# Three bf16 head groups in two passes over the query halves, with the first half's feed-forward part inside the second pass

## The chip, the cores and the metric

The kernel runs on all 8 cores of one Trainium2 chip, the same program on each core with its own data. The metric is the device time of the slowest core in microseconds (us). A profile is one execution, recorded on its slowest core. PE is TensorE, PEld its weight loads, DVE is VectorE, ACT is ScalarE, POOL is GpSimd, and SP is the engine that issues most DMAs.

## What is computed

One pre-norm transformer block in float32: 4 sequences of 1024 rows with 128 channels, 16 heads of 8 channels. Queries and keys are the normalised rows times one weight per channel, and the values are the normalised rows themselves.

```python
x = x + attention(layernorm(x))          # softmax over 1024 keys, 16 heads
h = bitlinear(layernorm(x), w_fc) + gate * (f @ v.T @ fast_b.T @ u.T)   # f = layernorm(x), 512 hidden
r = maximum(h, 0)
x = x + bitlinear(r * r, w_proj)         # ternary weights times a scale per row
```

## The kernel before

Each core owns 512 query rows (4 tiles of 128) of one sequence and reads all 1024 of its rows as keys. The heads lie in four groups of four. Group 0 takes its scores in float32, and groups 1 to 3 take them in bf16 with each number split into several bf16 parts. SP's DMAs put those parts into place (`KT`, `QT`).

The attention is one loop over 64 units (`UNITS`). A unit is one key tile and 1024 columns of scores: two heads by 512 queries in a wide unit, or four heads by 256 queries in a narrow one. For each unit ScalarE computes one Exp of 128x1024 from PSUM into the tile `E` (L423). The order of the work on TensorE is written out by hand. At each odd unit n it waits until Exp n is done, issues the scores of two later units (`score`, L565; at most three units ahead), then whatever `other_work(n)` puts at that place, and then the value products of units n-1 and n (`pv`, L585), which add up in one PSUM bank, `o_bank`. Two units at one odd n are called a pair below.

In the kernel before, units 0 to 15 are group 0, units 16 to 31 group 1 and units 32 to 47 group 2, all wide, so each takes all 512 queries. Units 48 to 55 are group 3 with the first 256 queries and units 56 to 63 group 3 with the last 256, both narrow. Groups 0 to 2 add up together in `o_bank` and leave it in one evacuation by VectorE (`evacuate`, L933), and each half of group 3 leaves in one of its own. `transpose_output` (L592) turns the result, and `add_attention` (L943 to L956) divides by the denominators and adds to `centred` and to `X`.

`other_work` holds the transposes of the two feed-forward weights at n = 33 and 41 (`W_AT`, L602), the output transposes at n = 49 and 57 (`OUT_AT`), the feed-forward transpose of the first query half at 59 (`FFN_T_AT`, L609) and half of its hidden layer at 61 (`FFN_H_AT`, L613). The other half of that hidden layer, its projection (L616), and all of the second half's feed-forward part come after the loop: evacuation, output transpose, `add_attention`, transpose of `centred`, copy to `fT` (L433), four hidden chunks (L613), Relu on ScalarE (L436), a product on VectorE (L1023), projection (L616), `y` (L1000), store (L323). All uses of the PSUM bank `aux_ps` go in turn: `take_aux` waits for the reader of the use before.

Of the kernel before, what the change touches and what calls it, by code (L numbers as in the profile page):

```python
# [48 lines left out]
VALUES_AT = [VALUES * g for g in range(GROUPS - 1)] + [0]  # L49
# [39 lines left out]
OUT_AT = [49, 57]  # L89
W_AT = [33, 41]  # L90
FFN_T_AT = 59
FFN_H_AT = 61
# [3 lines left out]
def build(nc, x_in, rot, ent, fast_b, w_fc, w_proj, u_in, v_in, gate, out):  # L96
    with ExitStack() as ctx:
# [20 lines left out]
        ffn_ps = aux_ps[:, 0:QW]  # L118

# [6 lines left out]
        late_h, late_p = bank(2), [b[:, 0:P] for b in (aux_ps, o_bank)]  # L126
# [74 lines left out]
        projected = sb("projected", [P, QT_TILES, C])  # L201
# [52 lines left out]
        s_late_relu, s_late_relu2 = sem("s_late_relu"), sem("s_late_relu2")  # L254
# [3 lines left out]
        s_scaled = sem("s_ffn_projected_scaled")  # L258
# [35 lines left out]
        @block.sync  # L294
        def _(sp):
            load_rows(sp, 0)
            for column, src in ((rot_c, rot), (ent_c, ent)):
                sp.dma_start(column[:, :], src.rearrange("h (d o) -> (h d) o", o=1)).then_inc(s_wr, 16)
            sp.dma_start(fb_sb[:, :], fast_b).then_inc(s_fbu, 16)
            sp.dma_start(u_sb[:, :, :], u_in.rearrange("(t p) r -> p t r", p=P)).then_inc(s_fbu, 16)  # L300
            sp.dma_start(v_sb[:, :], v_in).then_inc(s_lw, 16)
            sp.dma_start(gate_c[:, :], gate.rearrange("(a b) -> a b", a=1).to_broadcast([RANK, 1])).then_inc(s_lw, 16)
            sp.dma_start(wfc[:, :, :], w_fc.rearrange("(t p) c -> p t c", p=P)).then_inc(s_w, 16)
            sp.dma_start(wpj[:, :], w_proj).then_inc(s_w, 16)

# [12 lines left out]
            move(KT, KS, range(2 * GP, PAIRS))  # L318
            move(QT, QS, range(2 * GP, PAIRS))
            for i in range(QN):  # L320
                sp.wait_ge(s_y[i], 1)
# [7 lines left out]
        def _(pool):  # L329
# [46 lines left out]
            for i, (w, cols, above, below) in enumerate(layers):  # L376
# [3 lines left out]
                for step, (o, x, z, op) in enumerate(((above, above, below, ALU.subtract), (below, above, w, ALU.subtract),  # L380
# [5 lines left out]
            pool.wait_ge(s_scaled, QT_TILES)  # L386
            nc.gpsimd.tensor_tensor(out=y[:, 0:QT_TILES, :], in0=projected[:, :, :], in1=X[:, 0:QT_TILES, :],  # L387
                                    op=ALU.add).then_inc(s_y[0], 1)


        @block.scalar
        def _(act):
# [34 lines left out]
            second = slice(HC // 2, HC)  # L427
            act.wait_ge(s_fc, 2)
            nc.scalar.activation(relu[:, 0, second, :].rearrange("p c n -> p (c n)"), late_h, ACT.Relu).then_inc(s_late_relu, 1)  # L429
            act.wait_ge(s_late_relu, 1)  # L430
            nc.scalar.activation(relu2[:, 0, second, :], relu[:, 0, second, :], ACT.Square).then_inc(s_late_relu2, 1)
            act.wait_ge(s_fT, 2)
            nc.scalar.copy(fT[:, 1, :], tail_t).then_inc(s_fTc, 1)  # L433
            for c in range(HC):
                act.wait_ge(s_fc, 2 + c + 1)
                nc.scalar.activation(relu[:, 1, c, :], tail_h[c], ACT.Relu).then_inc(s_tail_relu, 1)  # L436

            act.wait_ge(s_finv, 1)
            act.wait_ge(s_fp, 1)
            for t in range(QT_TILES):  # L440
                nc.scalar.activation(projected[:, t, :], late_p[t], ACT.Copy,  # L441
                                     scale=finv[:, t:t + 1]).then_inc(s_scaled, 1)
# [3 lines left out]
        def _(pe):  # L446
# [171 lines left out]
            def hidden_half(i, ps):  # L618

                pe.wait_ge(s_fTc, 1)  # L620
                for j in range(HC // 2):
                    last = hidden(0, HC // 2 * i + j, ps[:, QW * j:QW * (j + 1)])
                last.then_inc(s_fc, 1)

            def other_work(n):
# [25 lines left out]
            for n, (G, jt, _) in enumerate(UNITS):  # L651
# [10 lines left out]
                if n % 2 == 1:  # L662
# [16 lines left out]
            ffn_transpose(1, tail_t)  # L679
            pe.wait_ge(s_late_relu2, 1)  # L680
            for c in range(HC // 2, HC):
                for t in range(QT_TILES):
                    last = project(0, t, c, late_p[t])
            last.then_inc(s_fp, 1)
# [3 lines left out]
            for c in range(HC):  # L688
                pe.wait_ge(s_relu2, 1 + c + 1)
# [24 lines left out]
        def _(dve):  # L714
# [220 lines left out]
            def add_attention(r, ps=aux_ps):  # L935
# [5 lines left out]
                dens = outputs[:, :, :, 0:VALUES * n].rearrange("p t h (g v) -> p (t h) g v", v=VALUES)[:, :, :, D:VALUES]  # L941
# [5 lines left out]
                for i, g in enumerate(groups):  # L947
                    for slots, channels in pieces(g, att, where):
                        last = nc.vector.tensor_tensor(
                            out=channels, in0=outputs[:, :, slots, VALUES * i:VALUES * i + D],  # L950
                            in1=rden[:, 0:nt, slots, i:i + 1].to_broadcast([P, nt, channels.shape[2], D]), op=ALU.mult)
                last.then_inc(s_att, 1)
                dve.wait_ge(s_att, r + 1)
                cols = slice(0, C) if r == 0 else LAST_CHANNELS
                for rows, done in ((centred, c_add if r == 0 else s_fn), (X, c_add)):
# [33 lines left out]
            def hidden_relu():  # L989
                half = slice(0, HC // 2)  # L990
                dve.wait_ge(s_fc, 1)
                nc.vector.tensor_scalar(relu[:, 0, half, :].rearrange("p c n -> p (c n)"), aux_ps, 0.0, None, ALU.max).then_inc(s_relu, 1)
                dve.wait_ge(s_relu, 1)
                nc.vector.tensor_tensor(out=relu2[:, 0, half, :], in0=relu[:, 0, half, :], in1=relu[:, 0, half, :],
                                        op=ALU.mult).then_inc(s_relu2, 1)

            def last_output(t):
                dve.wait_ge(s_fp, 2 + t)
                rows = QT_TILES + t
                return nc.vector.scalar_tensor_tensor(out=y[:, rows, :], in0=tail_p[t], scalar=finv[:, rows:rows + 1],  # L1000
                                                      in1=X[:, rows, :], op0=ALU.mult, op1=ALU.add)
# [3 lines left out]
            weight_masks()  # L1005
            centre_weights()
            copy_weights(0)
            copy_weights(1)
            evacuate(0)
            add_attention(0)  # L1010
# [5 lines left out]
            hidden_relu()  # L1016
            evacuate(2)
            add_attention(2, tail_att)
# [5 lines left out]
            dve.wait_ge(s_finv, QN)  # L1024
            for t in range(QT_TILES):
                last = last_output(t)
            last.then_inc(s_y[1], 1)

# [28 lines left out]
```

## Time and profile before

| what | before |
|---|---|
| median of three runs | 92.0 us (91.95 to 92.88) |
| the profiled execution | 92.0 us |
| its span, from the first to the last instruction | 90.3 us |
| PE busy | 78.7 us (87%) |
| ACT busy | 71.7 us (79%) |
| DVE busy | 41.5 us (46%) |
| chain that ended last | ACT 53%, PE 39% of the span |

The span is what the trace shows. The 1.7 us by which the execution is longer lie around it.

### The profile page before, as it was taken

To read this page: it belongs to the slowest core of one execution; us is meant where nothing else is said; L and a number is where in the kernel's file an instruction comes from. 1 tells how busy PE (TensorE), PEld (TensorE's weight loads), DVE (VectorE), ACT (ScalarE), POOL (GpSimd) and SP (SyncE) were. 2 spreads that over 40 slices of the span, in tenths; PEclk is the share of its full clock that TensorE was granted. 3 is DMA by queue.
4 is the path that set the end of the run, shared out by engine and by line. 5 is a ranking of instruction groups with operands and counts; after the bars stand their busy time and mean duration, and the time that the engine had idled before them with its cause. 6 is when DMAs were issued, how large, how long until landed. Compare 5 with 4: busy or idle time off the path is not lost.

```text
span 90.3 us, 1632 instructions; the slowest of 8 cores (88.9 to 90.3 us)
## 1 busy us (share of the span) xinstructions
PE 78.7 (87%) x636; PEld 29.3 (32%) x636; DVE 41.5 (46%) x120; ACT 71.7 (79%) x85; POOL 22.7 (25%) x40
## 2 busy tenths in 40 slices
PE   3999694999999987888889898899899999999960
PEld 1336263122222211121112211132255444568950
DVE  4497769999789508600000030030067035557450
ACT  4955816827888889999999999999999999707620
POOL 5866039800004999960000000000000000000030
PEclk9999999759999999999999999999999999999999
DMA  1655000003978897400000000000000000000003
GB/s 29 204 115 143 0 0 11 0 7 40 140 173 143 122 172 179 81 0 11 0 0 0 0 0 0 0 7 0 0 0 7 0 0 0 0 0 7 0 0 116
DMA packets 3898, 3.85 MB, mean 43 GB/s; under 512 B 1184, under 2 KB 2736, under 8 KB 3888
## 3 DMA queue, kind: packets, MB, share of 16 engines
q1 hardware_dynamic: 3744, 3.45, 19.3%
q10 hardware_dynamic: 144, 0.26, 1.0%
q8 instruction: 7, 0.11, 0.5%
q14 instruction: 3, 0.02, 0.1%
HBM read 1.09 MB, written 0.26 MB: 15 GB/s over the span
## 4 chain that ended last, share of the span: by engine, by line
ACT 53%; PE 39%; DVE 2%; issue 2%; DVEq 0%
ACT E L423 52%; PE psum L495 11%; PE psum L585 7%; PE psum L450 7%; PE psum L613 4%; PE psum L616 4%; PE psum L565 2%; PE psum L510 1%; PE psum L609 1%; ACT XT L407 1%; PE psum L592 1%; PE psum L466 1%; DVE warm L716 1%; PE psum L501 1%; DVE Q L806 1%
## 5 line engine op out<-in xcount | busy, mean ns | idle before, releaser
L423 ACT ACTIVATE E<-psum 128x1024 f32<-128x1024 f32 x62 | 57.8, 1087 | 4.1 <-PE psum L495 4.1
L585 PE MATMUL psum<-E,V 128*32 128x512 f32 (+1 forms) x320 | 35.4, 528 | 0.0
L565 PE MATMUL psum<-QT,KT 64*128 64x512 bf16 (+1 forms) x128 | 14.8, 324 | 4.3 <-ACT E L423 4.3
L565 PEld LDWEIGHTS psum<-QT,KT 64*128 64x128 bf16 x128 | 5.0, 93 | 23.5 <-ACT E L423 22.9
L387 POOL TENSOR_TENSOR y<-projected,X 128x256 f32<-128x256 f32 x1 | 0.7, 726 | 46.7 <-ACT projected L441 46.7
L585 PEld LDWEIGHTS psum<-E,V 128*32 128x32 f32 x320 | 7.4, 109 | 14.8 <-issue 9.5
L987 DVE COPY W<-psum 128x512 f32<-128x512 f32 x2 | 1.4, 692 | 21.2 <-PE psum L602 21.2
L495 PE MATMUL psum<-Q_with_shift,K 32*128 32x512 f32 x56 | 8.5, 680 | 2.0 <-ACT E L423 1.5
L450 PE MATMUL psum<-warm 128*128 128x512 bf16 x21 | 7.6, 517 | 1.5 <-DVE warm L716 1.5
L933 DVE COPY o_sb<-psum 128x256 f32<-128x256 f32 (+1 forms) x3 | 1.5, 513 | 9.2 <-PE psum L585 9.2
L382 POOL TENSOR_TENSOR w_above<-w_above,w_below 128x512 f32<-128x512 f32 x2 | 2.9, 1459 | 10.7 <-DVE w_below L925 10.7
L495 PEld LDWEIGHTS psum<-Q_with_shift,K 32*128 32x128 f32 x56 | 2.4, 200 | 8.3 <-ACT E L423 8.3
L616 PE MATMUL psum<-W,relu 128*128 128x128 f32 x32 | 4.2, 278 | 0.0
L613 PE MATMUL psum<-fT,W 128*128 128x256 f32 x16 | 4.2, 392 | 0.0
L450 PEld LDWEIGHTS psum<-warm 128*128 128x128 bf16 x21 | 2.5, 125 | 5.0 <-issue 3.3
L616 PEld LDWEIGHTS psum<-W,relu 128*128 128x128 f32 x32 | 3.9, 191 | 0.2
L367 POOL COPY V<-XN 128x128 f32<-128x128 f32 (+1 forms) x6 | 2.6, 484 | 4.6 <-DVE shift_all L823 4.6
L423 ACT ACTIVATE E<-psum,shift_all 128x1024 f32<-128x1024 f32 x2 | 2.1, 1110 | 1.8 <-PE psum L648 1.8
L968 DVE TENSOR_TENSOR w_fc<-w_fc,low_rank 128x512 f32<-128x512 f32 x1 | 1.7, 1743 | 3.6 <-POOL w_fc L384 3.6
L613 PEld LDWEIGHTS psum<-fT,W 128*128 128x128 f32 x16 | 2.8, 190 | 0.9 <-issue 0.6
L353 POOL TENSOR_TENSOR rstd<-var,neg_half 128x2 f32<-128x2 f32 x4 | 2.7, 700 | 1.1 <-DVE var L736 1.1
L429 ACT ACTIVATE relu<-psum 128x512 f32<-128x512 f32 x1 | 0.6, 598 | 2.9 <-PE psum L613 2.9
(126 smaller groups left out, 81.6 us busy)
## 6 DMA issues: line engine op xcount, KB each, us to landing
KT<-KS SPq DMA_DIRECT2D x6, 256.0 KB, 4.7
QT<-QS SPq DMA_DIRECT2D x6, 128.0 KB, 4.3
X<-in_x ACTq DMA_DIRECT2D x1, 256.0 KB, 3.5
X<-in_x SPq DMA_DIRECT2D x1, 256.0 KB, 3.3
w_fc<-in_L_ffn_w_fc SPq DMA_DIRECT2D x1, 256.0 KB, 3.7
w_proj<-in_L_ffn_w_proj SPq DMA_DIRECT2D x1, 256.0 KB, 4.6
out<-y SPq DMA_DIRECT2D x2, 128.0 KB, 2.0
u_sb<-in_L_ffn_u SPq DMA_DIRECT2D x1, 32.0 KB, 4.6
```

What stands on the lines that cost most here:

```text
L353: nc.gpsimd.tensor_tensor(out=rstd[:, tiles], in0=var[:, tiles], in1=neg_half[:, 0:STEP], op=ALU.pow).then_inc(s_rstd, 1)
L367: last = nc.gpsimd.tensor_copy(V[:, :, HG * g:HG * (g + 1), :][:, :, slots, at:at + D], channels)
L382: nc.gpsimd.tensor_tensor(out=o, in0=x, in1=z, op=op).then_inc(s_step, 1)
L423: nc.scalar.activation(E[:, n % SLOTS, :, :].rearrange("p k n -> p (k n)"), psum[:, HALF * first:HALF * (first + BANKS)], ACT.Exp, bias=sh ...
L450: nc.tensor.matmul(ps, warm[:, 0:P], warm[:, :], start=True, stop=True)
L495: last = nc.tensor.matmul(score_bank(n, bk), K0[rows, P * jt:P * (jt + 1)], queries[rows, :], start=True, stop=True, tile_position=(QUAD_R ...
L565: last = nc.tensor.matmul(score_bank(n, bk)[:, width * i:width * (i + 1)], KT[rows, x, P * jt:P * (jt + 1)], QT[rows, x, P * tiles[0]:P * ...
L585: last = nc.tensor.matmul(o_bank[VW * h:VW * (h + 1), columns], V[:, jt, HG * g + h, :], E[:, n % SLOTS, bk, width * i:width * (i + 1)], s ...
L613: return nc.tensor.matmul(ps, W1[:, P * c:P * (c + 1)], fT[:, f, :], start=True, stop=True)
L616: return nc.tensor.matmul(ps, relu2[:, f, c, P * t:P * (t + 1)], W2[:, c, :], start=c == 0, stop=c == HC - 1)
L933: nc.vector.tensor_copy(o_sb[r % 2][:, 0:width], o_bank[:, P * tiles[0]:P * tiles[0] + width]).then_inc(s_ev, 1)
L968: wc.link(nc.vector.tensor_tensor(out=wfc[:, :, :], in0=wfc[:, :, :], in1=low_rank[:, :, :], op=ALU.add))
```

## The change

The order of the groups becomes group 0 for all 512 queries (units 0 to 15), groups 1, 2, 3 for the first 256 queries (units 16 to 39), and groups 1, 2, 3 for the last 256 (units 40 to 63). All units from 16 on are narrow. The count of units and the size of an Exp stay as they were.

There are four evacuations in place of three: group 0 alone, groups 1 to 3 of the first half, groups 1 and 2 of the second half, group 3 of the second half. A value product that starts a new result waits for the evacuation of the one before it. The whole feed-forward part of the first half and its store now lie in the loop over the second half: the transpose at n = 43, the four hidden chunks at n = 45, 47, 49 and 51, the projections of the two tiles at n = 53 and 59. Relu and square of the first half go from halves on VectorE and ScalarE to four chunks on VectorE, and the first half's `y` goes from ScalarE and POOL to VectorE. The weight transposes move to n = 25 and 29, the output transposes to n = 19, 41 and 57. After the loop only the second half's work is left. The value products of unit 62 are issued as soon as its Exp is done, ahead of unit 63's.

```diff
-OUTPUTS = [(0, ALL), (1, ALL), (2, ALL), (3, PASSES[0]), (3, PASSES[1])]
-RESULTS = [(range(GROUPS - 1), ALL, len(OUTPUTS) - 1 - QN)]
-RESULTS += [([GROUPS - 1], tiles, len(OUTPUTS) - QN + f) for f, tiles in enumerate(PASSES)]
+OUTPUTS = [(0, ALL)] + [(g, tiles) for tiles in PASSES for g in range(1, GROUPS)]
+RESULTS = [([0], ALL, 0), (range(1, GROUPS), PASSES[0], GROUPS - 1), (range(1, GROUPS - 1), PASSES[1], 2 * GROUPS - 3),
+           ([GROUPS - 1], PASSES[1], 2 * GROUPS - 2)]
-OUT_AT = [49, 57]
-W_AT = [33, 41]
-FFN_T_AT = 59
-FFN_H_AT = 61
+W_AT = [25, 29]
+OUT_AT = [19, 41, 57]
+FFN_T_AT = 43
+FFN_H_AT = [45, 47, 49, 51]
+FFN_P_AT = [53, 59]
...
-            pool.wait_ge(s_scaled, QT_TILES)
-            nc.gpsimd.tensor_tensor(out=y[:, 0:QT_TILES, :], in0=projected[:, :, :], in1=X[:, 0:QT_TILES, :],
-                                    op=ALU.add).then_inc(s_y[0], 1)
...
-            second = slice(HC // 2, HC)
-            act.wait_ge(s_fc, 2)
-            nc.scalar.activation(relu[:, 0, second, :].rearrange("p c n -> p (c n)"), late_h, ACT.Relu).then_inc(s_late_relu, 1)
-            act.wait_ge(s_late_relu, 1)
-            nc.scalar.activation(relu2[:, 0, second, :], relu[:, 0, second, :], ACT.Square).then_inc(s_late_relu2, 1)
...
-                if jt == 0 and g == GROUPS - 1:
-                    pe.wait_ge(s_ev, PASSES.index(tiles) + 1)
+                if start and G > 0:
+                    pe.wait_ge(s_ev, FIRST_OUTPUTS.index(G))
...
-                if n == FFN_H_AT:
-                    take_aux((s_relu, 1))
-                    hidden_half(0, aux_ps)
+                if n in FFN_H_AT:
+                    c = FFN_H_AT.index(n)
+                    take_aux((s_relu, c + 1))
+                    hidden(0, c, ffn_ps).then_inc(s_fc, 1)
+                if n in FFN_P_AT:
+                    t = FFN_P_AT.index(n)
+                    pe.wait_ge(s_relu2, HC)
+                    take_aux((s_y[0], t + 1))
+                    for c in range(HC):
+                        last = project(0, t, c, ffn_p[t])
+                    last.then_inc(s_fp, 1)
...
-                    if width_of(G) == QW:
+                    if width_of(G) == QW and n < len(UNITS) - 1:
                         pv(G, jt - 1)
                     pv(G, jt)
-            hidden_half(1, late_h)
+                if n == len(UNITS) - 2:
+                    pv(G, jt)
             pe.wait_ge(s_ev, len(RESULTS))
             transpose_output(len(RESULTS) - 1, tail_att)
-            pe.wait_ge(s_relu2, 1)
-            take_aux((s_scaled, QT_TILES))
-            for c in range(HC // 2):
-                for t in range(QT_TILES):
-                    project(0, t, c, late_p[t])
             ffn_transpose(1, tail_t)
-            pe.wait_ge(s_late_relu2, 1)
-            for c in range(HC // 2, HC):
-                for t in range(QT_TILES):
-                    last = project(0, t, c, late_p[t])
-            last.then_inc(s_fp, 1)
             pe.wait_ge(s_fTc, 2)
```

## Rows read from the trace of the kernel before

**Rows 1.** Span and mean granted TensorE clock of single cores

```profile
core 2: 88.9 us, clock 1.000
...
core 7: 90.3 us, clock 0.981
```

**Rows 2.** Chain that ended last: start us, us, what

```profile
68.20 4.70 ACT E L423 x5
...
78.31 1.86 PE psum L585 x32
```

**Rows 3.** Timeline, wide units 41 to 43: start us, us, engine line op out<-in xcount

```profile
58.20 0.61 PE L565 MATMUL psum<-QT,KT 64*128 64x512 bf16 x4 [0.23 <-ACT E L423]
...
58.74 0.66 PE L602 MATMUL psum<-ident,w_proj 128*128 128x128 f32 x4
59.32 0.16 PEld L585 LDWEIGHTS psum<-E,V 128*32 128x32 f32 x8 [0.17 <-issue]
...
60.32 0.60 PE L565 MATMUL psum<-QT,KT 64*128 64x512 bf16 x4
```

**Rows 4.** Timeline, narrow units 51 to 55

```profile
67.77 0.61 PE L565 MATMUL psum<-QT,KT 64*128 64x256 bf16 x8
...
68.30 0.59 PEld L585 LDWEIGHTS psum<-E,V 128*32 128x32 f32 x16 [0.21 <-issue]
...
71.20 0.61 PE L565 MATMUL psum<-QT,KT 64*128 64x256 bf16 x8 [0.22 <-ACT E L423]
```

**Rows 5.** Timeline, TensorE work of the kinds that move

```profile
73.58 0.44 PE L592 MATMUL psum<-ident,o_sb 128*128 128x128 f32 x2
...
73.94 1.07 PE L585 MATMUL psum<-E,V 128*32 128x256 f32 x16
...
76.86 0.39 PE L565 MATMUL psum<-QT,KT 64*128 64x256 bf16 x4
...
77.18 1.13 PE L613 MATMUL psum<-fT,W 128*128 128x256 f32 x4
...
78.24 1.93 PE L585 MATMUL psum<-E,V 128*32 128x256 f32 x32
...
82.59 1.16 PE L616 MATMUL psum<-W,relu 128*128 128x128 f32 x8
```

**Rows 6.** Timeline of ScalarE, three single Exps

```profile
67.09 1.10 ACT L423 ACTIVATE E<-psum 128x1024 f32<-128x1024 f32 x1
68.20 1.02 ACT L423 ACTIVATE E<-psum 128x1024 f32<-128x1024 f32 x1
...
77.29 1.10 ACT L423 ACTIVATE E<-psum 128x1024 f32<-128x1024 f32 x1
```

**Rows 7.** Timeline, the chain of the second half after the loop

```profile
80.24 0.42 DVE L933 COPY o_sb<-psum 128x256 f32<-128x256 f32 x1 [0.48 <-PE psum L585]
...
81.49 0.21 DVE L943 RECIPROCAL rden<-psum 128x8 f32<-128x8 f32 x1 [0.82 <-PE psum L592]
...
82.00 0.22 DVE L956 TENSOR_TENSOR centred<-centred,att 128x64 f32<-128x64 f32 x1
...
82.75 0.37 ACT L433 COPY fT<-psum 128x256 f32<-128x256 f32 x1 [0.22 <-PE psum L609]
...
83.58 1.89 PE L613 MATMUL psum<-fT,W 128*128 128x256 f32 x8
...
87.15 0.61 DVE L1000 SCALAR_TENSOR_TENSOR y<-psum,fvar_inverse,X 128x128 f32<-128x128 f32 x2 [0.80 <-PE psum L616]
```

**Rows 8.** Timeline of VectorE, the products of `add_attention` for three groups

```profile
67.36 0.82 DVE L949 TENSOR_TENSOR att<-psum,rden 128x64 f32<-128x64 f32 x5
```

**Rows 9.** The page's clock in 40 slices; PE's timeline; a stretch (PEclk third from last)

```profile
PEclk9999999759999999999999999999999999999999
...
15.56 1.14 PE L495 MATMUL psum<-Q_with_shift,K 32*128 32x512 f32 x8 [1.21 <-ACT E L423]
...
17.00:18.00 1.00, 1.00 (x5) 0.20 (x6) 1.00 (x1) 1.00 (x2) 0.61 (x2) 0.50 0.00 0
```

More of the change, by code:

```diff
@@ L48 @@
 VALUES = D + 1
-VALUES_AT = [VALUES * g for g in range(GROUPS - 1)] + [0]
+VALUES_AT = [0] + [VALUES * g for g in range(GROUPS - 1)]
 HID, RANK = 512, 16
@@ L118, in build @@
         ffn_ps = aux_ps[:, 0:QW]
+        ffn_p = [aux_ps[:, P * t:P * (t + 1)] for t in range(QT_TILES)]
         rows_ps = [bank(4), bank(5)]
@@ L125, in build @@
         tail_att, tail_t = bank(HC), bank(HC + 1)[:, 0:QW]
-        late_h, late_p = bank(2), [b[:, 0:P] for b in (aux_ps, o_bank)]
         tail_p = [bank(HC + t)[:, 0:P] for t in range(QT_TILES)]
@@ L200, in build @@
         relu2 = sb("relu2", [P, QN, HC, QW])
-        projected = sb("projected", [P, QT_TILES, C])
         y = sb("y", [P, OT, C])
@@ L253, in build @@
         s_relu2 = sem("s_ffn_relu2")
-        s_late_relu, s_late_relu2 = sem("s_late_relu"), sem("s_late_relu2")
         s_tail_relu = sem("s_tail_relu")
@@ L257, in build @@
         s_finv = sem("s_ffn_variance_inverse")
-        s_scaled = sem("s_ffn_projected_scaled")
         s_y = [sem(f"s_y{i}") for i in range(QN)]
@@ L320, in _ @@
             for i in range(QN):
-                sp.wait_ge(s_y[i], 1)
+                sp.wait_ge(s_y[i], QT_TILES)
                 tiles = slice(QT_TILES * i, QT_TILES * (i + 1))
@@ L434, in _ @@
             for c in range(HC):
-                act.wait_ge(s_fc, 2 + c + 1)
+                act.wait_ge(s_fc, HC + c + 1)
                 nc.scalar.activation(relu[:, 1, c, :], tail_h[c], ACT.Relu).then_inc(s_tail_relu, 1)
-            act.wait_ge(s_finv, 1)
-            act.wait_ge(s_fp, 1)
-            for t in range(QT_TILES):
-                nc.scalar.activation(projected[:, t, :], late_p[t], ACT.Copy,
-                                     scale=finv[:, t:t + 1]).then_inc(s_scaled, 1)
         @block.tensor
@@ L616, in project @@
                 return nc.tensor.matmul(ps, relu2[:, f, c, P * t:P * (t + 1)], W2[:, c, :], start=c == 0, stop=c == HC - 1)
[L618 to L623, printed above, removed]
             def other_work(n):
@@ L666, in _ @@
                     other_work(n)
-                    if width_of(G) == QW:
+                    if width_of(G) == QW and n < len(UNITS) - 1:
                         pv(G, jt - 1)
                     pv(G, jt)
-            hidden_half(1, late_h)
+                if n == len(UNITS) - 2:
+                    pv(G, jt)
             pe.wait_ge(s_ev, len(RESULTS))
             transpose_output(len(RESULTS) - 1, tail_att)
-            pe.wait_ge(s_relu2, 1)
-            take_aux((s_scaled, QT_TILES))
-            for c in range(HC // 2):
-                for t in range(QT_TILES):
-                    project(0, t, c, late_p[t])
-            ffn_transpose(1, tail_t)
-            pe.wait_ge(s_late_relu2, 1)
-            for c in range(HC // 2, HC):
-                for t in range(QT_TILES):
-                    last = project(0, t, c, late_p[t])
-            last.then_inc(s_fp, 1)
+            ffn_transpose(1, tail_t)
             pe.wait_ge(s_fTc, 2)
@@ L688, in _ @@
             for c in range(HC):
-                pe.wait_ge(s_relu2, 1 + c + 1)
+                pe.wait_ge(s_relu2, HC + c + 1)
                 for t in range(QT_TILES):
@@ L940, in add_attention @@
                 outputs = ps[:, 0:P * nt].rearrange("p (t h v) -> p t h v", t=nt, h=HG)
-                dens = outputs[:, :, :, 0:VALUES * n].rearrange("p t h (g v) -> p (t h) g v", v=VALUES)[:, :, :, D:VALUES]
+                at = VALUES_AT[groups[0]]
+                dens = outputs[:, :, :, at:at + VALUES * n].rearrange("p t h (g v) -> p (t h) g v", v=VALUES)[:, :, :, D:VALUES]
                 dve.wait_ge(s_to, r + 1)
@@ L949, in add_attention @@
                         last = nc.vector.tensor_tensor(
-                            out=channels, in0=outputs[:, :, slots, VALUES * i:VALUES * i + D],
+                            out=channels, in0=outputs[:, :, slots, VALUES_AT[g]:VALUES_AT[g] + D],
                             in1=rden[:, 0:nt, slots, i:i + 1].to_broadcast([P, nt, channels.shape[2], D]), op=ALU.mult)
                 last.then_inc(s_att, 1)
+                if r == 0:
+                    return
                 dve.wait_ge(s_att, r + 1)
-                cols = slice(0, C) if r == 0 else LAST_CHANNELS
-                for rows, done in ((centred, c_add if r == 0 else s_fn), (X, c_add)):
+                cols = LAST_CHANNELS if n == 1 else slice(0, C)
+                for rows, done in ((centred, c_add if r == 2 else s_fn), (X, c_add)):
                     nc.vector.tensor_tensor(out=rows[:, where, cols], in0=rows[:, where, cols], in1=att[:, where, cols],
@@ L987, in copy_weights, with hidden_relu, output @@
                 nc.vector.tensor_copy(W1[:, :] if i == 0 else W2[:, :, :].rearrange("p c n -> p (c n)"), aux_ps).then_inc(s_wd, 1)
[L989 to L994, printed above, removed]
-                                        op=ALU.mult).then_inc(s_relu2, 1)
[L997 to L1001, printed above, removed]
+            def hidden_relu(c):
+                dve.wait_ge(s_fc, c + 1)
+                nc.vector.tensor_scalar(relu[:, 0, c, :], ffn_ps, 0.0, None, ALU.max).then_inc(s_relu, 1)
+                dve.wait_ge(s_relu, c + 1)
+                nc.vector.tensor_tensor(out=relu2[:, 0, c, :], in0=relu[:, 0, c, :], in1=relu[:, 0, c, :],
+                                        op=ALU.mult).then_inc(s_relu2, 1)
+            def output(f, t, ps):
+                dve.wait_ge(s_fp, QT_TILES * f + t + 1)
+                dve.wait_ge(s_finv, f + 1)
+                rows = QT_TILES * f + t
+                nc.vector.scalar_tensor_tensor(out=y[:, rows, :], in0=ps, scalar=finv[:, rows:rows + 1],
+                                               in1=X[:, rows, :], op0=ALU.mult, op1=ALU.add).then_inc(s_y[f], 1)
             row_magnitudes()
             weight_masks()
+            evacuate(0)
             centre_weights()
+            add_attention(0)
             copy_weights(0)
             copy_weights(1)
-            evacuate(0)
-            add_attention(0)
             evacuate(1)
@@ L1015, in _ @@
             ffn_variance(0)
-            hidden_relu()
+            for c in range(HC):
+                hidden_relu(c)
+            output(0, 0, ffn_p[0])
             evacuate(2)
-            add_attention(2, tail_att)
+            add_attention(2)
+            output(0, 1, ffn_p[1])
+            evacuate(3)
+            add_attention(3, tail_att)
             ffn_variance(1)
@@ L1023, in _ @@
                 nc.vector.tensor_tensor(out=relu2[:, 1, c, :], in0=relu[:, 1, c, :], in1=tail_h[c], op=ALU.mult).then_inc(s_relu2, 1)
-            dve.wait_ge(s_finv, QN)
             for t in range(QT_TILES):
-                last = last_output(t)
-            last.then_inc(s_y[1], 1)
+                output(1, t, tail_p[t])
 _WEIGHTS = ["L0_attn_rotation_params", "L0_attn_entangle_params", "L0_ffn_fast_b", "L0_ffn_w_fc", "L0_ffn_w_proj",
```

## The prediction

> **What bounds the kernel now.** I read the cores first. On core 7, the slowest, TensorE's mean clock is 0.981 of full speed and the span 90.3 us; core 2 has a clock of 1.000 and 88.9 us [rows 1]. So one fall of the clock is worth up to 1.4 us of a span.
>
> Next the chain that ended last. The reader is to see where it changes engine: it stays on ScalarE's Exps until 72.90 and is on TensorE's matmuls from then to the last projection [rows 2]. The loop's middle is thus bound by ScalarE, and everything behind it by TensorE.
>
> Then the timeline of one pair, to see how far TensorE is from being the bound in the middle. The Exp that started at 68.20 ended at 69.22 and the tenth after it at 78.39 [rows 6], so an Exp takes 0.917 us and a pair of units 1.83. In the same pair TensorE needs 0.54 for the scores (58.20 to 58.74) and 1.00 for the value products, seen from 59.32 to 60.32 where nothing waits [rows 3]. That is 1.54, so 0.29 of each pair is free. The narrow form costs the same: 0.53 for the scores (67.77 to 68.30), and a value group is recorded with 1.07 as in the wide form [rows 4, 5].
>
> Last I looked at what a late TensorE does to ScalarE. Behind the four output transposes of unit 49 the scores came at 67.77 [rows 4], and the next Exp started 1.11 after the one before it (67.09, 68.20) [rows 6], 0.19 late. The Exp that the scores had waited for ended one Exp ahead of 68.19 (67.09 + 1.10), at 67.27, so they came 0.50 after it, and 0.31 would have lost nothing. A group that is not late comes 0.15 after its Exp (71.20 against 78.39 - 8 x 0.917) [rows 4, 6]. So lateness beyond about 0.2 us is passed on to ScalarE.
>
> **The change, part by part.** Units 0 to 15 stay as they were, and so do the 64 Exps. I sum TensorE's work from unit 41's scores (58.20) [rows 3] to the end of the last value product (80.17 before: 78.24 + 1.93) [rows 5].
>
> *Before unit 41.* Four transposes cost 0.58 (58.74 to 59.32) [rows 3], 0.09 more than a pair's free 0.29 and the 0.2 of lateness hold. Three such groups now lie ahead of unit 41 (n = 19, 25, 29) where there was one (33), so +0.18 in all (0 to 0.3). The value products at unit 17 now wait for group 0's evacuation. A copy of 256 columns takes 0.42 [rows 7], so one of 512 takes by estimate 0.7; the scores (0.54) and the free 0.29 cover it, and I charge nothing (up to 0.3). Queued behind this wait are the scores of units 21 and 22, for which ScalarE would wait.
>
> *Unit 43.* The transpose of `centred` now waits for an `add_attention` of three groups. The five products of the four-tile form take 0.82 [rows 8]; four of half the size, a reciprocal, and an addition of 256 columns (0.42, as for the copy) come to some 1.5 us after the output transpose. TensorE is back at that place after value products (1.00) and scores (0.54), so the two are nearly level; I charge 0.15 (0 to 0.4). Chunks and projections afterwards have a pair or more between one and the next, while relu and square of a chunk are two passes of about 0.42 on VectorE, so their waits in the turn of `aux_ps` cost nothing. If that cover were gone, each would add what is missing of 0.9.
>
> *Units 41 to 63.* Ten score groups of 0.54 and a last half group of 0.27 make 5.67. Eleven value groups of 1.00 make 11.00, and the last two units, at half of 0.93 each and the pipeline's 0.07, another 1.00; the 32 records from 78.31 took 1.86 for four units [rows 2]. Two transposes take 0.36 (73.58 to 73.94) [rows 5], three times: 1.08. Four records of a hidden layer take 1.06 (77.18 to 78.24) [rows 5] and eight take 1.89 [rows 7], so a record is 0.21 and each start 0.21; a chunk of two records alone costs 0.63, four 2.52. Eight records of projection are seen with 1.16, less the 0.08 by which a group overlaps the next (0.44 against 0.36); the next group began 0.99 after it [rows 5, 7]. I take 1.05 (0.99 to 1.08), twice: 2.10. The sum is 23.37.
>
> The work put into these pairs is 5.70 us (1.08 + 2.52 + 2.10). Their free time is 11 x 0.29 + 0.2 = 3.39. So TensorE becomes the bound inside the loop, and the value products end at 58.20 + 0.18 + 0.15 + 23.37 = 81.90, 1.73 later than before. This is the step that turns the gain round: in the kernel before, much of the same work filled TensorE's waits after the loop.
>
> *After the loop.* The chain of the second half is now alone. From the end of the value products: 0.07 to the copy, 0.42 copy, 0.05, 0.44 transposes, 0.04, 0.73 from the reciprocal to the end of the addition (81.49 to 82.22), 0.05, 0.44 transposes, 0.03, 0.37 to `fT`, 0.07, and hidden starts after 2.71 in place of 3.41 (83.58 - 80.17) [rows 5, 7]. That gains 0.70. From there to `y` stays at 3.57 (83.58 to 87.15) while the clock holds, `y` at 0.61, and 2.54 from `y` to the span's end (90.3) with the store in it. The first store leaves SP's queue early and frees only 0.4 us of issue that was hidden.
>
> Without a change of clock: 92.0 + 1.73 - 0.70 = 93.0 us.
>
> *The clock.* In the early part TensorE stood still for 1.21 us at unit 0, then ran at its lower level, 1.2 GHz (0.50 granted from 17 to 18 us), over parts of two slices, and came back [rows 9]. Everywhere else it was granted 2.4 GHz. In the new chain after the loop TensorE is idle for 0.54, 0.82 and 0.47 us inside 2.71, which is 1.83 in three pieces, and nothing fills them. The four hidden chunks and the projections come right behind. If the clock falls there, 1.89 of hidden work alone would take twice as long. The early fall was worth 1.4 us between two cores [rows 1]; the projections are partly paced by relu and product, so I take 1.2 (0 to 1.9). That makes 94.2.
>
> The Trainium skill bears on this: "TensorE: Matmul & The Clock Gate", section "A second HAM failure mode: psum-queue depth-cycling", tells that frequent short idle spells between groups of matmuls can let the clock swing between its levels. The trace agrees in its one place.
>
> A rule that speaks against the change in another way is on the same page, section "LDWEIGHTS (loading the stationary operand)": a load takes its columns divided by 1.2 GHz, whatever the rows, so halving the queries doubles the loads for the same work. By it eight loads of 32 columns and four of 128 more per pair are 0.64 us, over 16 pairs 10.3, an estimate from that page; the sum would be about 103. By the rows the loads do grow so and cost nothing, as the next part shows.
>
> **The rivals.**
> 1. *TensorE bound and the clock falls after the loop*: 94.2 (93.5 to 95.2). For it speaks the early fall; against it that core 2 had none with the same program. Chance 0.50.
> 2. *TensorE bound, the clock holds*: 93.0 (92.4 to 93.5). For it speaks that pieces under a microsecond are shorter than the 1.21 that came before the fall. Chance 0.24.
> 3. *The put-in work costs only its stream time*: if loads and starts hide under the work in front, chunks cost 0.43, projections 0.86, transposes 0.22, in all 4.09 in place of 5.70, and 93.0 - 1.6 = 91.4. Against it: each group in the rows shows its start. Chance 0.14 (90.9 to 92.0).
> 4. *ScalarE stays the bound to the end* (the other side). It decides from 3.39 us of put-in work downwards. The last Exp would end at about 78.4 as before (78.39, less 0.19, plus 0.18), one unit's value products (0.47) and the pipeline's 0.07 later it is 78.9, 1.2 before the old end; 92.0 - 1.2 - 0.7 = 90.1. Against it stands even the stream sum of 4.09. Chance 0.10.
> 5. *The doubled loads come out into the open.* The loads of a pair's value products span 0.59 against 0.16 [rows 3, 4], the scores' grow alike, and if 0.65 in all fell on each of 16 pairs the time would rise towards 100. Against it: the pair's time on TensorE is the same in both forms [rows 3, 4]. Chance 0.02.
>
> **How the numbers follow.** The likeliest case is the first: 94.2 us. The range leaves out rival 4, half of rival 3 and rival 5, together 0.19: 91.4 to 95.2; the first case's own is 93.5 to 95.2. About 1% is what a measurement of this kernel can tell from no change, so faster means under 91.1 and slower over 92.9. Faster: rival 4 and a quarter of rival 3, 0.14. Within 1%: the rest of rival 3 and the lower two fifths of rival 2, 0.20. Slower: 0.66. The profiled execution equals the median of the runs shown (92.0), so the sum needs no shift.
>
> **What would show each step.** Right: Exps spaced wider than 0.92 us from unit 47 on, TensorE without idle time from 60 us to the end of the loop, chunks of 0.63 and projections of 1.05, value products ending near 82, hidden starting 2.7 us behind them, and a granted clock under 1.0 in the last slices. Wrong: Exps 0.92 apart to the last one (rival 4); the clock at 1.0 to the end (rival 2); a pair over 1.6 without put-in work (rival 5). The prediction would fail most simply if the put-in groups are cheaper between score and value groups than where they stand now, or if the tail's idle pieces are longer than summed.

## The result and the profile after

The changed kernel takes 95.24 us (median; 95.22 to 95.78), the kernel before 92.13 in the same comparison: a ratio of 1.0335, 95% interval 1.0266 to 1.0404. It is slower, as forecast, by 3.1 us where 2.2 were forecast, and 0.04 us outside the range.

| what | before | after |
|---|---|---|
| the profiled execution | 92.0 us | 95.23 us |
| its span | 90.3 us | 93.1 us |
| time around the span | 1.7 us | 2.1 us |
| PE busy | 78.7 us | 81.9 us |
| ACT busy | 71.7 us | 70.5 us |
| chain that ended last | ACT 53%, PE 39% | PE 55%, ACT 36% |

Span and mean granted TensorE clock of all cores of the changed kernel, against [rows 1]:

```profile
core 0: 90.3 us, clock 0.980
core 1: 90.9 us, clock 0.981
core 2: 91.3 us, clock 0.981
core 3: 89.8 us, clock 1.000
core 4: 92.7 us, clock 0.963
core 5: 93.1 us, clock 0.963
core 6: 90.5 us, clock 0.980
core 7: 89.7 us, clock 1.000
```

In its profiled execution no core of the kernel before is under 0.981. (Other executions of it show 0.959 on a core. The trace that has such a core, that of the run with more work on POOL below, has a longer early fall there and a granted clock of 1.00 from 82 to 90 us, past its last matmul.) These eight cores are an experiment of their own. Cores 3 and 7 had no fall of the clock and needed 89.8 and 89.7 us. Cores 0, 1 and 6 had the early fall alone and needed 90.3 to 90.9. Core 2 had one fall, after the loop, and needed 91.3: 1.5 more than core 3. Cores 4 and 5 had both, and they set the time; in each of the other three executions, too, the slowest core shows 0.963 or 0.964.

The chain that ended last, on core 5 (start us, us, what), against [rows 2, 3, 5, 7]:

```profile
32.45 25.98 ACT E L417 x28
...
58.56 0.61 PE psum L548 x8
...
63.04 0.63 PE psum L595 x2
...
71.73 1.09 PE psum L598 x8
...
74.36 1.00 PE psum L567 x16
75.37 0.60 PE psum L548 x8
...
80.31 1.91 PE psum L567 x32
82.22 0.02 issue
82.24 0.44 DVE o_sb L907
...
84.88 3.46 PE psum L595 x8
88.34 1.78 PE psum L598 x14
...
90.15 0.03 DVE y L974
```

From unit 41's scores (58.56) on, the chain is on TensorE alone; before, that began 14 us later. A hidden chunk costs 0.63 and a projection 1.09. The value products end at 82.22, and the eight hidden records of the second half start 2.66 later and take 3.46, where the kernel before has 1.89 [rows 7].

ScalarE's timeline of the same core shows what the put-in work does to the Exps (the wait before a group stands in brackets):

```profile
65.04 1.94 ACT L417 ACTIVATE E<-psum 128x1024 f32<-128x1024 f32 x2 [0.20 <-PE psum L548]
67.21 1.94 ACT L417 ACTIVATE E<-psum 128x1024 f32<-128x1024 f32 x2 [0.23 <-PE psum L548]
69.38 1.94 ACT L417 ACTIVATE E<-psum 128x1024 f32<-128x1024 f32 x2 [0.24 <-PE psum L548]
71.56 1.94 ACT L417 ACTIVATE E<-psum 128x1024 f32<-128x1024 f32 x2 [0.23 <-PE psum L548]
74.19 5.61 ACT L417 ACTIVATE E<-psum 128x1024 f32<-128x1024 f32 x6 [0.69 <-PE psum L548]
80.35 1.02 ACT L417 ACTIVATE E<-psum 128x1024 f32<-128x1024 f32 x1 [0.56 <-PE psum L548]
```

With a chunk in each pair, two Exps take 2.17 (65.04 to 67.21) in place of 1.83; before the Exps at 74.19 and 80.35 it waits 0.69 and 0.56 for the pairs with a projection.

Busy time by stretches of 1 us on core 5 (us; PE, PEld, DVE, ACT, POOL; granted clock; DMA share and GB/s):

```profile
82.00:83.00 1.00, 0.45 (x6) 0.20 (x2) 0.43 (x1) 0.00 (x0) 0.00 (x0) 1.00 0.00 0
83.00:84.00 1.00, 0.18 (x3) 0.02 (x1) 0.73 (x5) 0.00 (x0) 0.00 (x0) 1.00 0.00 0
...
85.00:86.00 1.00, 1.00 (x3) 0.80 (x4) 0.14 (x1) 0.18 (x1) 0.00 (x0) 0.62 0.00 0
86.00:87.00 1.00, 1.00 (x4) 0.82 (x3) 0.42 (x1) 0.53 (x2) 0.00 (x0) 0.50 0.00 0
```

TensorE is busy for 0.45 and 0.18 of two stretches behind the loop, and then, just after the hidden layer starts (84.88), it runs at 1.2 GHz. The same hidden layer on core 2, where the clock fell, and on core 3, where it did not (TensorE's timelines):

```profile
83.18 3.68 PE L595 MATMUL psum<-fT,W 128*128 128x256 f32 x8 [0.46 <-ACT fT L422]
```

```profile
83.41 1.99 PE L595 MATMUL psum<-fT,W 128*128 128x256 f32 x8 [0.46 <-ACT fT L422]
```

And core 3's `y` (VectorE's timeline), 3.60 after its hidden layer starts, where core 5 needs 5.27 (84.88 to 90.15):

```profile
87.01 0.61 DVE L974 SCALAR_TENSOR_TENSOR y<-psum,fvar_inverse,X 128x128 f32<-128x128 f32 x2 [0.72 <-PE psum L598]
```

The idle spells are no different on the two. TensorE waits 0.55, 0.82 and 0.46 us between the value products and the hidden layer on every one of the eight cores, and the clock fell on three of them. What decides that is not shown.

### The profile page after: what moved, and what is told of

It reads as the page before. It is cut to its first block, busy times and chain, and to the rows that moved or that the text cites. A ratio compares the mean times of both kernels' runs of the same rounds, so it can differ in the third digit from the quotient of the medians.

```text
span 93.1 us, 2030 instructions; the slowest of 8 cores (89.7 to 93.1 us)
## 1 busy us (share of the span) xinstructions
PE 81.9 (88%) x830; PEld 37.9 (41%) x830; DVE 44.4 (48%) x133; ACT 70.5 (76%) x81; POOL 22.2 (24%) x39
## 3 DMA queue, kind: packets, MB, share of 16 engines
HBM read 1.09 MB, written 0.26 MB: 15 GB/s over the span
## 4 chain that ended last, share of the span: by engine, by line
PE 55%; ACT 36%; DVE 3%; issue 2%; DVEq 0%
ACT E L417 35%; PE psum L567 16%; PE psum L478 11%; PE psum L433 7%; PE psum L595 6%; PE psum L548 6%; PE psum L598 4%; PE psum L574 1%; PE psum L493 1%; PE psum L591 1%; ACT XT L401 1%; PE psum L449 1%; DVE warm L690 1%; PE psum L484 1%; DVE Q L780 1%
## 5 line engine op out<-in xcount | busy, mean ns | idle before, releaser
L417 ACT ACTIVATE E<-psum 128x1024 f32<-128x1024 f32 x62 | 58.4, 1049 | 6.4 <-PE psum L478 4.2
L567 PE MATMUL psum<-E,V 128*32 128x256 f32 (+1 forms) x448 | 35.6, 424 | 0.1
L567 PEld LDWEIGHTS psum<-E,V 128*32 128x32 f32 x448 | 11.6, 109 | 15.1 <-issue 6.8
L548 PE MATMUL psum<-QT,KT 64*128 64x256 bf16 x192 | 14.8, 271 | 2.2 <-ACT E L417 2.1
L548 PEld LDWEIGHTS psum<-QT,KT 64*128 64x128 bf16 x192 | 8.0, 94 | 14.4 <-ACT E L417 12.5
L595 PE MATMUL psum<-fT,W 128*128 128x256 f32 x16 | 6.3, 520 | 0.5 <-ACT fT L422 0.5
L595 PEld LDWEIGHTS psum<-fT,W 128*128 128x128 f32 x16 | 3.5, 241 | 2.0 <-issue 0.8
L965 DVE TENSOR_SCALAR relu<-psum 128x256 f32<-128x256 f32 x4 | 1.7, 425 | 4.5 <-PE psum L595 4.5
L425 ACT ACTIVATE relu<-psum 128x256 f32<-128x256 f32 x4 | 1.5, 383 | 2.4 <-PE psum L595 2.4
L974 DVE SCALAR_TENSOR_TENSOR y<-psum,fvar_inverse,X 128x128 f32<-128x128 f32 x4 | 1.3, 349 | 3.8 <-PE psum L598 3.8
```

The costliest lines, as they stand in the source:

```text
L417: nc.scalar.activation(E[:, n % SLOTS, :, :].rearrange("p k n -> p (k n)"), psum[:, HALF * first:HALF * (first + BANKS)], ACT.Exp, bias=sh ...
L548: last = nc.tensor.matmul(score_bank(n, bk)[:, width * i:width * (i + 1)], KT[rows, x, P * jt:P * (jt + 1)], QT[rows, x, P * tiles[0]:P * ...
L595: return nc.tensor.matmul(ps, W1[:, P * c:P * (c + 1)], fT[:, f, :], start=True, stop=True)
L965: nc.vector.tensor_scalar(relu[:, 0, c, :], ffn_ps, 0.0, None, ALU.max).then_inc(s_relu, 1)
```

## The experiments

**The tail filled.** Warm matmuls, whose results nobody reads, in TensorE's three idle spells after the loop.

```diff
+            warm_up(2, bank(0))
             pe.wait_ge(s_ev, len(RESULTS))
             transpose_output(len(RESULTS) - 1, tail_att)
+            warm_up(3, bank(0))
             ffn_transpose(1, tail_t)
+            warm_up(2, bank(0))
             pe.wait_ge(s_fTc, 2)
```

> The changed kernel with 2, 3 and 2 warm matmuls (128x512 bf16, about 0.22 us each) put into TensorE's three idle spells after the loop; nothing else differs. Theory (the put-in work makes TensorE the bound in the loop, and then the clock falls because the chain after the loop leaves TensorE idle): no core falls to the lower clock after the loop, the eight hidden records take 1.9 us in place of 3.46 on every core, and the time is 95.2 - 1.7 = 93.5 us (93.0 to 93.9), still slower than before. Rival (the hidden layer is slow on the slowest core for another cause, as a wait on ScalarE's relu or weight loads that nothing overlaps): hidden stays at about 3.5 us there and the time at 95.2 or more.

Measured: 93.51 us, ratio to before 1.0149 (1.006 to 1.0238). In the profiled execution no core's clock fell after the loop. Over all four executions one of 32 cores shows 0.963, against 15 of 32 (0.963 or 0.964) in the changed kernel. TensorE's timeline on the slowest core:

```profile
82.04 0.61 PE L434 MATMUL psum<-warm 128*128 128x512 bf16 x2
...
82.94 0.81 PE L434 MATMUL psum<-warm 128*128 128x512 bf16 x3
...
84.82 1.99 PE L596 MATMUL psum<-fT,W 128*128 128x256 f32 x8
```

Adding matmuls that compute nothing took 1.7 us off (95.24 to 93.51). The fall of the clock and its price are shown; so is that the idle spells bring it about, since only they were changed. The rest of the loss, 1.4 us against before, is not the clock's.

**The put-in work left out, with the tail filled.**

```diff
-                if n in FFN_H_AT:
-                    ...
-                    hidden(0, c, ffn_ps).then_inc(s_fc, 1)
-                if n in FFN_P_AT:
-                    ...
-                        last = project(0, t, c, ffn_p[t])
...
-            output(0, 0, ffn_p[0])
+            output(0, 0, centred[:, 0, :])
```

> The changed kernel with the three groups of warm matmuls after the loop (as in the run that filled the tail), and without the first half's hidden chunks and projections (its output is then the sum of centred and X with the variance's inverse); the narrow groups, the two passes and all four evacuations stay. Theory (what moves the value products' end is the summed put-in work, 4.7 us of it here gone): Exps stay 0.917 us apart to the last one, the value products end at about 79.4 us in place of 82.2, and the time is 93.5 - 2.8 = 90.7 us (90.3 to 91.3). Rival (the order of the groups, the waits for the added evacuations or the narrow loads cost in the loop): Exps wider apart also without the put-in work, value products past 80.5, 92 us or more.

Measured: 90.49 us, ratio 0.983 (0.9748 to 0.9913). The chain that ended last:

```profile
32.49 44.31 ACT E L418 x48
...
77.33 1.99 PE psum L568 x32
```

The chain stays on ScalarE's Exps from 32.49 to 76.80, 0.92 apart, and the value products end at 79.32, 2.8 earlier than with the work and the filled tail (82.11). So neither the narrow groups, nor the order of the groups, nor the waits for four evacuations cost anything to speak of in the loop. Of the 3.0 us between the two runs 2.7 lie in the span (91.2 and 88.5 on the slowest cores) and come from the put-in chunks and projections.

**The narrow form alone**, in the kernel before.

```diff
-OUTPUTS = [(0, ALL), (1, ALL), (2, ALL), (3, PASSES[0]), (3, PASSES[1])]
+OUTPUTS = [(0, ALL)] + [(g, tiles) for g in range(1, GROUPS) for tiles in PASSES]
```

> The kernel before, with groups 1 and 2 also taken as two narrow halves each (group by group, so the order of groups and everything else stays). It has the doubled number of score and value instructions of the changed kernel and none of its moves. Theory (the narrow form costs TensorE nothing): 92.1 us, within 0.6. Rival (weight loads that double in number come into the open): 16 pairs lose up to 0.3 us each against ScalarE beyond what they have free, 93 to 97 us.

Measured: 92.84 us, ratio 1.005 (1.0015 to 1.0086); by the medians 0.7 above the kernel before, just outside the 0.6 expected. In the chain, 39 Exps:

```profile
32.93 36.00 ACT E L423 x39
```

Before, the same 39 Exps took 35.96. The doubled instructions cost nothing in the loop. The loss lies mostly in time around the span, which is 2.55 us in the profiled execution and 1.7 to 2.5 in the others, against 1.7 before.

**An emptied tail in the kernel before.**

```diff
-            hidden_half(1, late_h)
             pe.wait_ge(s_ev, len(RESULTS))
             transpose_output(len(RESULTS) - 1, tail_att)
-            pe.wait_ge(s_relu2, 1)
-            take_aux((s_scaled, QT_TILES))
-            for c in range(HC // 2): ...
             ffn_transpose(1, tail_t)
-            pe.wait_ge(s_late_relu2, 1)
-            for c in range(HC // 2, HC): ...
```

> The kernel before, with the first query half's second hidden part, its relu and square on ScalarE and its projection left out (its output is then the sum of centred and X); so TensorE has nothing between the steps of the second half's chain after the loop. Theory (an emptied chain after the loop costs the clock): the hidden layer of the second half starts 0.7 us earlier, the clock falls on some cores behind it and costs 1.7 there, the time is 92.1 - 0.7 + 1.7 = 93.1 us (92.3 to 93.5): less work and slower. Rival (the fall belongs to the put-in work in the loop or to the narrow groups): clocks of 0.98 or 1.000 only, and 91.4 us.

Measured: 92.11 us, ratio 0.9981 (0.9936 to 1.0026). Some 3 us of TensorE's work left out gain nothing. The expectation was 1 us too high; the cores of the profiled execution show why:

```profile
core 0: 87.9 us, clock 1.000
...
core 5: 90.1 us, clock 0.978
...
core 7: 90.2 us, clock 0.979
```

On cores 5 and 7 the clock fell after the loop, and on them it had not fallen early; the other cores, core 0 aside, had the early fall alone and 88.8 to 89.3 us. I had added the new fall to the core that already had the early one. Against core 0, which had none, the fall costs 2.2 of the span; from hidden to `y` it is 5.33 on core 7 (81.99 to 87.32) against 3.68 on core 0. Four of the other nine executions have a core at 0.962 (90.6 to 91.0 us); where its clock fell is not on record. Core 7's TensorE:

```profile
81.09 0.44 PE L599 MATMUL psum<-ident,centred 128*128 128x128 f32 x2 [0.82 <-DVE centred L935]
81.99 2.86 PE L603 MATMUL psum<-fT,W 128*128 128x256 f32 x8 [0.46 <-ACT fT L429]
84.65 2.78 PE L606 MATMUL psum<-W,relu 128*128 128x128 f32 x16
```

The half of the first half's feed-forward part that the kernel before kept behind its loop thus held TensorE's clock there, besides being work that hid in waits.

**The projection back behind the loop**, in the changed kernel: 16 records in the three idle spells, chunks still in the loop.

```diff
-FFN_P_AT = [53, 59]
...
+            take_aux((s_y[0], 1))
+            pe.wait_ge(s_relu2, HC)
+            project(0, 0, 0, late_p[0]); project(0, 0, 1, late_p[0])
             pe.wait_ge(s_ev, len(RESULTS))
             transpose_output(len(RESULTS) - 1, tail_att)
+            project(0, 0, 2, late_p[0]); project(0, 0, 3, late_p[0]).then_inc(s_fp, 1)
+            project(0, 1, 0, late_p[1]); project(0, 1, 1, late_p[1])
             ffn_transpose(1, tail_t)
+            project(0, 1, 2, late_p[1]); project(0, 1, 3, late_p[1]).then_inc(s_fp, 1)
             pe.wait_ge(s_fTc, 2)
```

> The changed kernel with the projection of the first half taken out of the loop (units 53 and 59) and put into TensorE's idle spells after it, as 4, 8 and 4 records; relu, square and hidden chunks stay in the loop. Theory: the work put into the pairs from unit 41 on falls from 5.8 to 3.6 us, about what they have free (3.4), so ScalarE stays the bound nearly to the end and the value products end near 79.7 in place of 82.2; the chain after the loop grows by 0.4, its spells are filled and no core falls there, so hidden takes 1.9. Span about 88.8, time 91.0 us (90.4 to 92.0). Rival (the loss lies in the order of the groups and its added evacuations, not in the summed work): the value products end past 81 and the time stays above 93.

Measured: 92.13 us, ratio 0.9998 (0.9963 to 1.0032): 3.1 us better than the changed kernel, but 1.1 above the expectation. The chain that ended last:

```profile
71.27 6.53 ACT E L416 x7
...
78.33 1.99 PE psum L566 x32
80.32 0.64 PE psum L597 x4
...
83.02 1.99 PE psum L594 x8
```

The clock held and hidden starts 2.70 behind the value products although 16 records were put in front of it. But the value products end at 80.32, 0.6 later than expected, and from 71.27 on ScalarE is the bound again. Its loss in the four pairs with a chunk (64 to 71 us) was final: the free time of the later pairs can't bring a saturated ScalarE back. That makes the span 89.4 where 88.8 were expected; the other 0.5 us is by how much the median lies above the profiled execution (91.64).

**Chunks in every other pair**, on top of the last run.

```diff
-FFN_H_AT = [45, 47, 49, 51]
+FFN_H_AT = [45, 49, 53, 59]
...
-            for c in range(HC):
+            for c in range(HC - 1):
                 hidden_relu(c)
             evacuate(2)
             add_attention(2)
+            hidden_relu(HC - 1)
```

> The run with the first half's projection after the loop, with its four hidden chunks at units 45, 49, 53 and 59 in place of 45, 47, 49 and 51. The summed put-in work is the same 3.6 us. Theory A (a pair's free time can't be saved up: lateness beyond 0.2 us is lost to ScalarE at once, and a pair with nothing put in gives back at most what TensorE is late): a chunk of 0.63 behind an empty pair loses 0.63 - 0.29 - 0.2 = 0.14 in place of 0.34, the value products end 0.5 to 0.7 us earlier, time 91.5 us. Theory B (only the sum of put-in work against the sum of free time counts): no change, 92.1 us.

Measured: 91.39 us, ratio 0.9912 (0.988 to 0.9944). This is faster than both kernels, by 0.8 us against before, which is under 1% and yet clear of the interval, and by 3.9 against the changed one, measured in another comparison. ScalarE and, in the chain, the value products:

```profile
64.87 14.28 ACT L416 ACTIVATE E<-psum 128x1024 f32<-128x1024 f32 x15 [0.20 <-PE psum L547]
```

```profile
78.09 1.86 PE psum L566 x32
79.95 0.64 PE psum L597 x4
```

The same sum of work in other places is 0.7 us shorter, where theory B has no change: B falls, and A's 91.5 holds. The value products end 0.37 earlier than in the last run (79.95 and 80.32), 0.50 counted from the start of the loop's long row of Exps (32.29 and 32.16), at the low end of A's 0.5 to 0.7.

**The early fall.** Five warm matmuls in TensorE's wait for the first Exp, in the kernel before.

```diff
+            warm_up(5, aux_ps)
             ahead = 2
             for n, (G, jt, _) in enumerate(UNITS):
```

> The kernel before with five warm matmuls (128x512, about 1.1 us) in TensorE's wait for the first Exp at 14.4 us. Theory (the early fall of the clock, too, comes from an idle spell of TensorE): all eight cores stay at clock 1.000, the slowest span falls from 90.3 to about 89.2, and the time to 91.1 us. Rival (the fall is set by something else than the spell, as the float32 products that follow): clocks of 0.981 stay and the time is 92.1 us.

Measured: 93.33 us, ratio 1.0163 (1.0101 to 1.0225), where 91.1 was expected. In the profiled execution (92.02 us) all eight clocks are 0.999 or 1.000. In each of the other three one or two cores show 0.981 or 0.982, and these are the slowest there (91.5 to 92.4 us). So the fill makes the early fall rarer, which points to the idle spell, but does not remove it: that the spell is the whole cause is not shown. The time did not follow. TensorE's timeline on the slowest core of the profiled execution:

```profile
16.19 1.13 PE L496 MATMUL psum<-Q_with_shift,K 32*128 32x512 f32 x5
17.69 1.12 PE L496 MATMUL psum<-Q_with_shift,K 32*128 32x512 f32 x3 [0.38 <-issue]
```

The first score group takes 2.6 us in place of 1.14, without a lower clock and with a wait for nothing that the profile shows; all eight cores have such a wait there, of 0.37 to 0.84. What a longer program changed there was not found out, and for the time this run is inconclusive.

**Time around the span.** Three runs asked what adds 0.4 us there. One put 200 matmuls into TensorE's branch that these inputs don't take, one 400 memsets on POOL, one 200 small matmuls behind the first warm-up.

```diff
             with pe.If(general == 1):
                 maxima()
+                warm_up(200, aux_ps)
```

> The kernel before with 200 matmuls added to TensorE's program inside the branch that these inputs don't take, so that they are never executed. In the runs so far the time exceeds the span by 1.7 us for the kernel before and by 2.1 to 2.5 for kernels with 180 to 210 more matmuls. Theory (the length of the program is paid for outside the span): span about 90.3 as before, time 0.4 us more, 92.5. Rival (what lies around the span varies by itself, or comes with executed matmuls): time within 0.2 of before, 92.1.

```diff
+            for i in range(400):
+                nc.gpsimd.memset(scratch[:, i:i + 1], 0.0)
             pool.wait_ge(s_scaled, QT_TILES)
```

> The kernel before with 400 memsets of one column each on POOL, in the 46 us in which it waits for the first half's projection. It asks what makes the time exceed the span by 2.1 to 2.2 us in the changed kernel (2030 executed instructions) where it is 1.7 in the kernel before (1632), in the one without the first half's feed-forward part (1984) and in the one with 200 matmuls that are never executed. Theory A (the number of executed instructions, whatever the engine): 2032 executed, span as before, 90.3, and the time 2.1 to 2.2 above it. Theory B (something of TensorE's program alone): time 1.7 above the span.

```diff
             warm_up(WARM_UP[0], o_bank)
+            for _ in range(200):
+                nc.tensor.matmul(o_bank[:, 0:8], warm[:, 0:P], warm[:, 0:8], start=True, stop=True)
```

> The kernel before with 200 matmuls of 8 columns behind the first warm-up on TensorE, 400 more executed instructions there; they put off the loop by several us, so only the difference of time and span counts here. Theory A (number of executed instructions, whatever the engine) and theory B (TensorE's program alone): 2.1 to 2.2 us above the span. Rival C (neither: it belongs to what the changed kernel does in the loop, such as its early store): 1.7 above the span.

Measured: time less the span of the slowest core is 1.71, 1.70 and 1.75 us in the three profiled executions, as before. The first takes 95.96 us (ratio 1.041, 1.0376 to 1.0444), which neither forecast had (92.5 and 92.1), all of the loss inside the span; the second 92.26 (ratio 1.001, 0.9971 to 1.0049); the third 101.69, put off as said. So code that is not executed, the number of executed instructions and the length of TensorE's program fall as explanations of the 0.4 us. What is left is the last run's rival, that it belongs to something the changed kernel does in the loop. Its example, the early store, falls as well: the run without the put-in work has it (issued at 76.09) and shows 1.7, and the two runs with the projection behind the loop store both halves at the end and show 2.2. The narrow form alone, up to 2.55, has nothing of the changed kernel's loop but the form. No mechanism is known, and it stays open.

## Where the prediction held, and where it failed

The sign was right, and so were the two causes: TensorE late in the loop and its clock behind it. The size was too small by 1.0 us. Three terms came out larger than forecast, by 0.32, 0.50 and 0.43; without any one of these excesses the time would lie inside the range. Term by term, from the profiled executions (92.0 and 95.23):

| term | forecast | measured |
|---|---|---|
| end of the value products (80.17 before) | +1.73 | +2.05 (82.22) |
| from there to the second half's hidden layer (3.41) | -0.70 | -0.75 (2.66) |
| hidden to `y` (3.57): the clock | +1.2 | +1.70 (84.88 to 90.15) |
| `y` to the span's end (2.54) | 0 | -0.20 |
| time around the span (1.7) | 0 | +0.43 |
| sum | +2.23 | +3.23 |

**The value products' end.** Chunks came at 0.63 as forecast and projections at 1.09, just over the upper bound, for the 1.05 taken. The transpose at unit 43 waited 0.04 where I charged 0.15, and the scores of unit 57 waited 0.06. From unit 41's scores to the end it was 23.66 against 23.52. The other 0.18 is the start: 58.56 in place of 58.38, and on this core the loop's Exps had begun 0.22 later (32.45, against 32.23 in the chain before). In the run without the put-in work the value products end at 79.32, so the whole term is that work.

**The free time.** The step that adds up the pairs' free time (11 x 0.29 + 0.2 = 3.39) is unsound. It did no harm here, as TensorE was late all through the stretch. But the two runs with the projection behind the loop show that a pair's free time is lost unless TensorE is late in that very pair; by the sum, the value products of the first of them were expected at 79.7, and they ended at 80.32.

**The chain after the loop** came out within 0.05.

**The price of the clock** is the step that failed: the mechanism was right and the term too small. I took 1.2 and noted 0 to 1.9; it is 1.70 on core 5 (5.27 from hidden to `y` against 3.57 before, and 3.60 on core 3 of the same execution), 1.5 between the spans of core 2 and core 3, and 1.7 between the medians with and without the filled tail. The reason given for the lower value, that the projections are partly paced by relu and product, does not hold: the 3.46 of the hidden layer alone are 1.47 over the 1.99 of core 3, and relu and product wait for it. The 1.4 of the early fall [rows 1] was nearer, but it is no price by itself: other cores of the kernel before with that fall needed 89.2 to 90.1 us, 0.3 to 1.2 over core 2. The forecast also charged the new fall to a core that already had the early one. That was not argued, and it was luck that it came true: in the profiled execution of the emptied tail the two falls landed on different cores.

Three idle spells of 0.46 to 0.82 us, 1.8 in all, came before hidden records at half speed on cores 2, 4 and 5, and filling them removed it. The Trainium skill tells in "TensorE: Matmul & The Clock Gate", section "A second HAM failure mode: psum-queue depth-cycling", that frequent short idle spells between groups of matmuls can let the clock swing between its levels. The trace agrees on those three cores.

**Around the span** is the second failed term. I put its change at nothing, since the profile before shows nothing there that the change would touch. It is 0.43 us, and its cause is not known.

**The rivals.** A clock that holds (93.0) is the filled tail's 93.51, so that rival's mechanism was the right description of all but the clock; some 0.4 of its 93.51 lie around the span, which it did not have. Work at its stream time alone (91.4) falls by the chain: a chunk costs 0.63 and a projection 1.09, where that rival has 0.43 and 0.86. A stay on ScalarE (90.1) falls by the waits before the Exps. Loads in the open fall by the narrow form alone, with 36.00 us for 39 Exps against 35.96. By the figure of "LDWEIGHTS (loading the stationary operand)", on the same page of the Trainium skill, the sum would have been about 103, an estimate; here the measurement decides against it.

## What to carry to other kernels

Before moving work out of a tail into a loop, ask what the tail's waits were worth: work that fills them is free there, and it can also hold TensorE's clock for the matmuls that come next. In a loop whose bound is another engine, judge put-in work pair by pair: what goes beyond the pair's free time and the small lateness that the buffers allow is lost at once, so spread it with empty pairs between, and let what is left fill the tail. Here that took 0.9% off the kernel before where the move itself added 3.4%.

## What the runs showed of the hardware

- The clock's fall is a matter of single cores: one program in one run has cores with none, one and two falls, 89.7 to 93.1 us. The time is that of the unluckiest core, so two falls that land on different cores (the profiled execution of the emptied tail, slowest core 90.2) cost less than two on the same core.
- Code that is never executed is not free. With 200 matmuls more in the branch not taken, TensorE waited 3.35 us for nothing that the profile shows, just behind it, and the mean clocks of the cores fell to 0.945 to 0.964. Its timeline there:

```profile
17.77 0.40 PE L650 MATMUL psum<-warm 128*128 128x128 bf16 x2 [3.35 <-issue]
```

- Time around the span is 1.7 to 1.8 us in seven of these kernels and 2.1 to 2.3 in four (the changed one, the filled tail, and the two with the projection behind the loop), with the narrow form alone between 1.7 and 2.55. Open.
